# Two pointwise layers in plain float32 instead of three float32r terms, and other slots for them

## The diff under test

Layers 2 and 4 are one plain float32 matmul a block in place of three float32r ones. The high and low parts of both gates, and of the second and fourth weights, are no longer made. Layer 2 starts in slot 1 instead of 2 and takes its blocks in the order in which the convolution makes them; the convolution's gate, which overwrites the same buffer, waits for the matmul instead of for the low part. The second norm has four slots instead of three, so layers 3 and 4 stay in their slots. Layer 3 keeps its three terms.

```diff
-        PW2_AT = 2
+        PW2_AT = 1
         LN2_AT = PW2_AT + TAIL // 2
-        FFN_AT = LN2_AT + 3
-        LN1_AT = LN2_AT - 1 + TAIL
+        FFN_AT = LN2_AT + 4
+        LN1_AT = FFN_AT + TAIL - 4
...
# GpSimd
-                    k = i - PW2_AT
-                    if tail and k < TAIL // 2 - 2:
-                        for j in (2 * k + 4, 2 * k + 5):
-                            tail_lo(gate[:, j * N:(j + 1) * N], gate_hi_ready, (b - 1) * TAIL + j, j % 4,
-                                    gate_parts)
...
-                    if tail and conv and 0 <= j - 1 < TAIL:
-                        tail_lo(gate2[:, (j - 1) % 2, :], gate2_hi_ready, (b - 1) * TAIL + j - 1,
-                                2 + (j - 1) % 2, gate2_parts)
...
# TensorE
-            def pw2_block(b, j):
-                if j >= 2:
-                    pe.wait_ge(x2_ready, b * TAIL + j - 1)
+            def pw2_block(b, k):
+                j = block_at(k)
+                if k >= 2:
+                    pe.wait_ge(x2_ready, b * TAIL + k - 1)
...
-                pe.wait_ge(gate_parts, b * TAIL + j + 1)
-                three_terms(bank[3 + j % 2], w2_part, part[:, j % 4, :, :]).then_inc(pw2_done, 1)
+                nc.tensor.matmul(bank[3 + k % 2][:, :], wbd2_b[:, :], gate[:, j * N:(j + 1) * N], start=True,
+                                 stop=True).then_inc(pw2_done, 1)
...
-                    pe.wait_ge(gate2_parts, n - 1)
+                    pe.wait_ge(gate2_ready, n - 1)
...
-                    three_terms(bank[3 + j % 2], w4_part, part[:, 2 + j % 2, :, :]).then_inc(pw4_done, 1)
+                    nc.tensor.matmul(bank[3 + j % 2][:, :], wbd4[:, :], gate2[:, j % 2, :], start=True,
+                                     stop=True).then_inc(pw4_done, 1)
...
-                    if tail and i == FFN_AT:
+                    if tail and i == LN2_AT + 3:

                         pe.wait_ge(ln2_ready, b)
...
-                            pe.wait_ge(w2_ready, 3 * b)
+                            pe.wait_ge(w2_ready, b)
...
# ScalarE: gate_hi (four calls ahead, then two a slot) and the part of gate2 in ffn_block are gone
-                act.wait_ge(x2_ready, b * TAIL + (TAIL if j < 2 else j + 1))
+                act.wait_ge(x2_ready, b * TAIL + TAIL)
...
# VectorE
                 if tail and half == 0:
-                    dve.wait_ge(gate_parts, (b - 1) * TAIL + at + 1)
+                    dve.wait_ge(pw2_done, (b - 1) * TAIL + i + 1)
...
-                    dve.wait_ge(gate2_parts, n - 1)
+                    dve.wait_ge(pw4_done, n - 1)
...
-                        dve.wait_ge(w2_ready, 3 * b - 2)
-                        nc.vector.tensor_copy(w2_part[:, 0, :], wbd2_b[:, :]).then_inc(w2_ready, 1)
-                        dve.wait_ge(w2_ready, 3 * b - 1)
-                        nc.vector.tensor_tensor(w2_part[:, 1, :], wbd2_b[:, :], w2_part[:, 0, :],
-                                                ALU.subtract).then_inc(w2_ready, 1)
```

More of the change, by code:

```diff
@@ L100, in build @@
         t_out = sb("t_out", [P, 2, 2, N])
-        part = sb("part", [P, 4, 2, N], F32R)
+        part = sb("part", [P, 2, 2, N], F32R)
         tapped = gate[:, PAIRS * BAND:PAIRS * BAND + 9 * P].rearrange("p (t o) -> p t o", t=9)
@@ L169, in build @@
         wsca = sb("wsca", [P, P])
-        w2_part = sb("w2_part", [P, 2, P], F32R)
         w3_part = sb("w3_part", [P, 2, P], F32R)
-        w4_part = sb("w4_part", [P, 2, P], F32R)
         col = sb("col", [P, 16])
@@ L259, in build @@
         w2_ready = sem("w2_ready")
-        gate_hi_ready = sem("gate_hi_ready")
-        gate_parts = sem("gate_parts")
         x2_hi_ready = sem("x2_hi_ready")
         x2_parts = sem("x2_parts")
-        gate2_hi_ready = sem("gate2_hi_ready")
-        gate2_parts = sem("gate2_parts")
         pw2_done = sem("pw2_done")
@@ L637, in split_lo, with x2_lo @@
                 pool.wait_ge(split_done, q * len(PIECES) + piece + 1)
[L639 to L644, removed]
+            def x2_lo(b, j):
+                n = b * TAIL + j
+                pool.wait_ge(x2_hi_ready, n + 1)
+                pool.tensor_tensor(part[:, j % 2, 1, :], res[:, j * N:(j + 1) * N], part[:, j % 2, 0, :],
+                                   ALU.subtract).then_inc(x2_parts, 1)
+                pool.wait_ge(x2_parts, n + 1)
             for piece in range(len(PIECES)):
@@ L650, in batch @@
                 for i in range(SLOTS):
-                    k = i - PW2_AT
-                    if tail and k < TAIL // 2 - 2:
-                        for j in (2 * k + 4, 2 * k + 5):
-                            tail_lo(gate[:, j * N:(j + 1) * N], gate_hi_ready, (b - 1) * TAIL + j, j % 4,
-                                    gate_parts)
[L656 to L659, removed]
+                    if tail and 0 <= i - FFN_AT + 1 < TAIL:
+                        x2_lo(b - 1, i - FFN_AT + 1)
                     following = (b, i // BLOCKS + 1) if i < SPLIT_AT else (b + 1, 0)
@@ L879, in _ @@
             pe.wait_ge(pads_zeroed, 1)
[L881 to L885, removed]
-            def pw2_block(b, j):
-                if j >= 2:
-                    pe.wait_ge(x2_ready, b * TAIL + j - 1)
+            def pw2_block(b, k):
+                j = block_at(k)
+                if k >= 2:
+                    pe.wait_ge(x2_ready, b * TAIL + k - 1)
                 elif not (isinstance(b, int) and b == 0):
-                    pe.wait_ge(sum_ready, b * TAIL - 1 + j)
-                pe.wait_ge(gate_parts, b * TAIL + j + 1)
-                three_terms(bank[3 + j % 2], w2_part, part[:, j % 4, :, :]).then_inc(pw2_done, 1)
+                    pe.wait_ge(sum_ready, b * TAIL - 1 + k)
+                nc.tensor.matmul(bank[3 + k % 2][:, :], wbd2_b[:, :], gate[:, j * N:(j + 1) * N], start=True,
+                                 stop=True).then_inc(pw2_done, 1)
             def ffn_block(b, j):
@@ L935, in batch @@
                         if i == PW2_AT:
-                            pe.wait_ge(w2_ready, 3 * b)
+                            pe.wait_ge(w2_ready, b)
                         for j in range(2):
                             pw2_block(b - 1, 2 * (i - PW2_AT) + j)
-                    if isinstance(b, int) and b == 1 and i == PW2_AT:
+                    if isinstance(b, int) and b == 1 and i == PW2_AT + 1:
                         swap_first(1, EARLY, B)
@@ L1055, in ffn_block @@
                 n = b * TAIL + j
[L1056 to L1062, removed]
                 if j < TAIL:
@@ L1087, in batch @@
                 for i in range(SLOTS):
[L1088 to L1095, removed]
                     if tail and 0 <= i - FFN_AT + 1 < TAIL:
@@ L1102, in batch @@
                         gate_block(b, i)
-                    if tail and PW2_AT <= i < PW2_AT + TAIL // 2 - 2:
-                        for j in range(2):
-                            gate_hi(b - 1, 2 * (i - PW2_AT) + 4 + j)
                     if tail and i == 0:
@@ L1215, in weights_out @@
                         prep(nc.vector.tensor_copy(wbd4[lanes, own], bank[7][lanes, 3 * P + C:4 * P]))
-                    prep(nc.vector.tensor_copy(w4_part[:, 0, :], wbd4[:, :]))
-                    prep(nc.vector.tensor_tensor(w4_part[:, 1, :], wbd4[:, :], w4_part[:, 0, :], ALU.subtract))
                     dve.wait_ge(vector_landed, 16 * 22)
@@ L1439, in gate_block, with pw2_pair @@
                     accum_out=gsum[lanes, at:at + 1]).then_inc(gate_done, 1)
[L1441 to L1447, removed]
+            def pw2_pair(b, k0):
+                for k in (k0, k0 + 1):
+                    j = block_at(k)
+                    dve.wait_ge(pw2_done, b * TAIL + k + 1)
+                    if k % 4 == 0:
+                        dve.wait_ge(res_landed[k // 4], b * 32 + 32)
                     xb = res[:, j * N:(j + 1) * N]
-                    nc.vector.scalar_tensor_tensor(out=xb, in0=bank[3 + j % 2][:, :],
+                    nc.vector.scalar_tensor_tensor(out=xb, in0=bank[3 + k % 2][:, :],
                                                    scalar=col[:, BETA1:BETA1 + 1], in1=xb,
                                                    op0=ALU.mult, op1=ALU.add).then_inc(x2_ready, 1)
-                for j in (j0, j0 + 1):
-                    dve.wait_ge(x2_ready, b * TAIL + j + 1)
+                for k in (k0, k0 + 1):
+                    j = block_at(k)
+                    dve.wait_ge(x2_ready, b * TAIL + k + 1)
                     nc.vector.bn_stats(stats2[:, j, :], res[:, j * N:(j + 1) * N]).then_inc(bn2_done, 1)
@@ L1467, in gate_ffn @@
                 ins.then_inc(gate2_ready, 1)
[L1469 to L1472, removed]
             def add_ffn(b, o):
@@ L1534, in batch @@
                         add_ffn(b - 1, i - FFN_AT - 2)
-                    if tail and not conv and 0 <= i - FFN_AT - 1 < TAIL:
-                        gate_ffn_lo(b - 1, i - FFN_AT - 1)
                     if nxt and i == LN1_AT:
```

## The computation

```python
y = pw(ln2d(x, ln1_w, ln1_b), pw1_w, pw1_b)      # 64 -> 128 channels
y = dwconv3(y, dw_w, dw_b)                       # depthwise 3x3
y = y[:, :64] * y[:, 64:]                        # the gate
s = y.mean(axis=(2, 3), keepdims=True)
y = y * sigmoid(pw(s, sca_w, sca_b))
x = x + beta1 * pw(y, pw2_w, pw2_b)              # layer 2
y2 = pw(ln2d(x, ln2_w, ln2_b), pw3_w, pw3_b)     # second norm, layer 3
y2 = y2[:, :64] * y2[:, 64:]                     # the second gate
out = x + beta2 * pw(y2, pw4_w, pw4_b)           # layer 4
```

## The kernel as it stood

| what | us |
| --- | --- |
| median of 3 runs (lowest, highest) | 4492.56 (4484.49, 4501.14) |
| the profiled execution, its span | 4486.92, 4485.1 |
| one pass (2728.50 to 2899.70 us), TensorE busy in it | 171.20, 153.99 |
| GpSimd, VectorE, ScalarE busy in it | 111.77, 107.63, 104.25 |
| granted clock, as a share: layers 3 and 4 (2742.60 to 2829.50), the rest to 2899.70 | 1.00, 0.93 |
| the three float32r matmuls of one layer-2 block, from its first to the next block's first (2852.24 to 2852.94) | 0.70 |
| the last 105 us (4380 to 4485): TensorE, VectorE, ScalarE busy | 66.78, 81.26, 59.90 |

### Profiler output for the unedited kernel

How to read it: one execution, slowest core, us unless ns; L and a number is a source line. 1 busy time by engine, 2 the same in 40 slices (tenths; PEclk the granted TensorE clock), 3 DMA queues, 4 the chain that set the end, 5 groups by cost and what they waited for, 6 DMA issues and landing times.

```text
span 4485.1 us, 132672 instructions
## 1 busy us (share of the span) xinstructions
PE 4117.9 (92%) x49856; PEld 3278.2 (73%) x49856; DVE 3141.9 (70%) x5386; ACT 2486.5 (55%) x3782; POOL 2059.2 (46%) x1621
## 2 busy tenths in 40 slices
PE   5999999999999998999899889898888989898996
PEld 4999999999999985666666666666666666666663
DVE  7778888888888884666566566656666566666667
ACT  2555555555555543466576476575575575565665
POOL 3111111111111113576576566666666666666753
PEclk9999999999999998999999999999999999999996
DMA  1344444444444446453453453453452543543532
GB/s 40 84 122 125 124 126 126 126 124 124 125 124 126 126 118 142 113 127 89 100 130 83 102 126 88 101 128 79 113 125 65 129 103 87 119 106 81 132 89 56
DMA packets 366414, 488.09 MB, mean 109 GB/s; under 512 B 30048, under 2 KB 292448, under 8 KB 341600
## 3 DMA queue, kind: packets, MB, share of 16 engines
q1 hardware_dynamic: 362928, 484.73, 43.8%
q10 hardware_dynamic: 3248, 0.24, 0.0%
HBM read 350.65 MB, written 134.22 MB: 108 GB/s over the span
## 4 chain that ended last, share of the span: by engine, by line
PE 66%; POOL 10%; ACT 9%; issue 9%; DVE 6%; ACTq 0%; POOLq 0%; DMA 0%; DVEq 0%; SPq 0%
PE bank L697 18%; PE bank L868 12%; PE bank L852 10%; PE bank L689 10%; PE bank L682 8%; POOL part L642 5%; POOL split L634 4%; PE bank L909 3%; ACT t_gate L1069 3%; ACT rawc L1024 2%; PE bank L883 2%; ACT t_out L1074 1%; PE bank L885 1%; PE bank L884 1%; ACT part L1051 1%
## 5 line engine op out<-in xcount | busy, mean ns | idle before, releaser
L868 PE MATMUL bank<-split,w_hi 128*128 128x512 f32 x4608 | 1215.9, 409 | 0.5 <-issue 0.5
L987 ACT ACTIVATE res<-bank 128x512 f32<-128x512 f32 x1024 | 556.1, 595 | 804.4 <-PE bank L689 804.4
L868 PEld LDWEIGHTS bank<-split,w_hi 128*128 128x128 f32 x4608 | 841.6, 192 | 170.6 <-issue 0.9
L1436 DVE SCALAR_TENSOR_TENSOR gate<-bank,col_o,t_gate 64x512 f32<-64x512 f32 x512 | 379.4, 743 | 806.7 <-ACT t_gate L1032 802.6
L601 POOL TENSOR_TENSOR res<-res,rawc 128x512 f32<-128x512 f32 x256 | 266.0, 1039 | 1356.0 <-DMA res<-in_x 1154.9
L634 POOL TENSOR_TENSOR split<-rawc,split 64x640 fp32r<-64x640 f32 (+1 forms) x512 | 773.6, 1511 | 225.0 <-DVE split L1425 176.9
L697 PE MATMUL bank<-t_out,res 128*64 128x68 f32 x24576 | 844.5, 225 | 2.5 <-DVE res L1251 2.5
L689 PE MATMUL bank<-t_out,res 64*128 64x134 f32 x8192 | 838.6, 282 | 5.3 <-DVE res L1233 5.3
L1032 ACT ACTIVATE t_gate<-bank,col_o 64x512 f32<-64x512 f32 x512 | 350.5, 685 | 883.6 <-PE bank L868 874.6
L697 PEld LDWEIGHTS bank<-t_out,res 128*64 128x64 f32 x24576 | 771.7, 137 | 68.4 <-DVE res L1251 2.8
L642 POOL TENSOR_TENSOR part<-gate,part 128x512 fp32r<-128x512 f32 x496 | 652.6, 1316 | 334.4 <-ACT part L1043 247.7
(11 more groups left out here) (150 smaller groups left out, 4069.7 us busy)
## 6 DMA issues: line engine op xcount, KB each, us to landing
rawc<-l_out SPq DMA_DIRECT2D x192, 576.0 KB, 7.5
res<-in_x SPq DMA_DIRECT2D x256, 256.0 KB, 3.0
l_out<-res SPq DMA_DIRECT2D x256, 256.0 KB, 2.3
stage<-l_out SPq DMA_DIRECT2D x512, 128.0 KB, 2.9
res<-l_out SPq DMA_DIRECT2D x128, 512.0 KB, 6.9
out_y<-t_out SPq DMA_DIRECT2D x256, 256.0 KB, 3.1
rawc<-l_out SPq DMA_DIRECT2D x64, 544.0 KB, 7.1
stage<-in_L_conv_pw_w ACTq DMA_DIRECT2D x4, 32.0 KB, 3.3
```

Source lines behind the costliest of these rows:

```text
L868: mm = nc.tensor.matmul(acc[:, :], w_hi[:, t, :], window(slice(0, P), i % 2, t), start=False, stop=(t == 8), skip_group_check=True)
L987: nc.scalar.activation(z[:, par, c, :, :].rearrange("p m u -> p (m u)"), bank[(1, 5)[par] + c][:, :], ACT.Copy, scale=SLOPE).then_inc(z_sc ...
L1436: nc.vector.scalar_tensor_tensor(out=gate[lanes, at * N:(at + 1) * N], in0=CONV_BANKS[i % 4][0:C, :], scalar=col_o[0:C, 2:3], in1=t_gate[: ...
```

## A guess before measuring

TensorE was taken to set the pace, busy 154.0 of 171.2 us a pass. 17.6 - 6.1 - 1 = 10.5 us a pass, 158 in fifteen, plus about 5 in the last: 4492.6 - 163 = about 4330 us, between 4295 and 4385.

## Measured

New time over old: 0.9512, so faster.

The changed kernel takes 4271.26 us (median of 4 runs, 4270.2 to 4276.82) against 4489.9 us before in the same comparison: a ratio of 0.9512, with a 95% interval of 0.9492 to 0.9533. That is 219 us less.

What follows compares the result with a forecast made beforehand.

Steps and rivals of the forecast that it cites:

- the right main cause: In the fifteen convolving passes, waits for GpSimd and VectorE, caused by splitting operands, were said to take most of TensorE's unused time.
- its sum of TensorE's lost time in a pass: In a convolving pass: 13.4 us of waits with small ones, plus about 4.2 us of slower matmuls; together 17.6 us.
- The term for the removed waits: In each convolving pass, waits for the convolution's split, low parts and third weights should go, with slower matmuls: 17.6 us.
- The third weights' wait: In each convolving pass, TensorE's 3.3 us wait for the split third weights should be hidden.
- the given reason: The fourth slot for the second norm should hide the 3.3 us wait for the split third weights.
- The price of plain float32: In layers 2 and 4, 0.89 us a block against 0.70, so 0.19 more; 32 blocks, 6.1 us a pass.
- The new and remaining waits: Layer 2's earlier start puts the sigmoid's table load right before the second weights' wait; 1 us a pass kept.
- The last pass: Without a convolution, its ScalarE and VectorE chain stays; the weights' split and a few waits are worth about 5 us.

## Review

### Why the prediction was wrong

It named the right direction and the right main cause, but came to 163 us where 219 were measured. The step that failed is its sum of TensorE's lost time in a pass: it counted only the waits for operands and put the stand of TensorE at the edge of the loop over the passes at nothing, though the trace had it. That stand was worth 62 to 66 us, more than the whole miss of 56.

**The main cause of the gain: the gates' low and high parts stood between TensorE and its work.** With these parts and those of the second weights made again, the gates' parts waited for again, and the matmuls and slots of the change kept, the kernel took 4437.46 us in place of 4271.26: 166 of the 219 us. In that run TensorE waits 3.8 us a pass for the convolution's split, which is behind the parts in GpSimd's queue, 3.0 us for low parts of the second gate ahead of layer 4's matmuls, and 2.4 us (1.3 in the change) for the second weights; behind the long waits the matmuls go slower, at 3.34 to 3.57 us in place of 2.38 or 1.98.

**What the prediction missed: the loop's edge, 60 to 67 us.** Passes 2 to 14 are a hardware loop with 12 jumps back. Before, TensorE stood for 2.4 to 5.2 us ahead of the first matmul behind each jump, and behind nine of the twelve the next 18 matmuls took 3.8 to 4.2 instead of 2.38 us. The profile calls nine of these waits "issue", since nothing that it shows released them, and puts three down to VectorE's gate. The prediction gave them no term; the pass whose waits it added up (13.4 us) had one of 3.2 us, and its sum leaves it out. It goes with the fetching of instructions: DMA queue q8 moved 51 instruction packets per 1000 us before and none after. The kernel before with 99 unused instructions ahead of its loop, and nothing else changed, took 4433.86 us (ratio to before 0.9862, 0.9837 to 0.9887; 62 to 66 us less), without the gap and without the packets. The changed kernel with unused instructions outside its loop took 4331.62 us, 60 us more than without them, with both. All eight kernels that were traced agree: where the loop's body touches 8 blocks of 256 instructions of TensorE's program the gap is there, and where it touches 7 it isn't. The change took 64 instructions out of the body and moved its start, so that it fell into 7. This part of the gain is owed to layout. The splits have nothing to do with it, and the kernel before could have had it alone.

The Trainium skill, Runtime: NRT & Kernel Launch, "Instruction fetch mechanics", says that TensorE's instruction memory holds 128 KiB, 2048 instructions, and is refilled in blocks of 16 KiB, 256 instructions. The trace agrees on the block (0.90 MB in 55 packets). By that page of the Trainium skill an estimate of the limit is 8 blocks in all, which with one block fetched ahead leaves 7 for a body; the seven and eight of the runs fit it. The same page of the Trainium skill also says that a taken branch whose target is not in the current window of two pages forces a DMA fetch of the target page before execution can continue; here the jump back over a body of 1631 instructions in 7 blocks needed no q8 packet, so the measurement differs.

**The term for the removed waits was right in kind.** 17.6 us a pass were to go (13.4 of waits, 4.2 of slower matmuls behind them). Of the waits it named, those for the convolution's split (4.8 us) and for the third weights (3.3) are gone, and those for low parts are 0.9 us in place of 4.7; only the small one for the norm's result stayed, and it grew.

**The third weights' wait went, though the given reason doesn't hold.** The prediction credited the fourth slot that the change gives to the second norm. With three slots again there was no wait for them, and with the parts made again there was none either. What the two runs share with the change, and not with before, is that layer 2 ends one slot earlier. Then the small bias matmuls come in slot 12 and not 13, and an even slot's convolution block has 18 matmuls of low terms in addition to its nine (from 2660.02 to 2664.6 us, 4.6 us, against 2.3 for an odd one), which is time for VectorE to split the weights. VectorE also had them ready sooner: before, 6.1 us after the start of the bias matmuls, with a 1.56 us copy for the convolution's split ahead of them in its queue; with three slots again, 4.9 us after it, with that copy behind them. That this is the reason was read from the traces and not tried by itself. (The change with three slots for the norm was slower, 4353.64 us, by another wait: VectorE began each pass 3.5 us later and held up the second weights. Why is open.)

**The price of plain float32 was close.** 0.19 us a block was predicted. Measured are 0.86 against 0.70 us in layer 2 and 0.95 against 0.80 in layer 4: 0.16 and 0.15, so 5.0 us a pass in place of 6.1.

**The new and remaining waits were put too low.** The prediction kept 1 us a pass; it is 4.0: 1.3 for the second weights, as foreseen, 1.3 for the norm's result (0.65 before), 0.9 for layer 3's parts and 0.5 for the second gate. So a pass gained 17.6 - 5.0 - 4.0 = 8.6 us beside the edge. The trace has from the first pass's start to the last convolution matmul 2662.5 us before and 2464.2 after; less the 62 to 66 for the edge that is 132 to 136 us in fifteen passes, 8.8 to 9.1 each, where 10.5 were predicted. So without the edge, and by the profiled executions, the whole change is worth 151 to 155 us (3.9 of them ahead of the first pass), and not 163.

**The last pass gained 14.5 us, not 5.** From the last convolution matmul to the end it was 111.7 us and is 97.2. No run tried this part by itself.

The parts of the 219 us, by runs: the kernel before, moved so that its loop touches 7 blocks, 62 us less than before; the change with the parts put back is within 4 us of that (4437.46 and 4433.86), so that the dearer matmuls and what the change gives beside the parts (no wait for the third weights, shorter waits for the splits) about cancel; and without the parts, 166 us less. Together that is 224 us; the kernel before alone ranged from 4481 to 4506 us in these comparisons.

### What to carry to other kernels

When a helper engine makes operands for the pacing engine, price its whole queue: what stands behind the parts there is delayed too, and each wait is paid a second time in slower matmuls. Read every idle stretch of the pacing engine, those without a releaser above all; one of some 4 us in each turn of a loop was worth 1.4% of this kernel. Check, too, that the waits that are summed are all the waits of the list. Where a change alters a loop's length or the code ahead of it, compare the packets of the instruction queues before and after: a gain or loss may be one of layout, which some unused instructions ahead of the loop will show (99 here).

### What the runs showed of the hardware that was not expected

A loop body of 1695 TensorE instructions that touched 8 blocks of 256 instructions cost 2.4 to 5.2 us of standing still at each of its 12 edges (47.8 us in all), and 14.6 us of slower matmuls behind nine of them, with 9 packets of 16.4 KB fetched in each turn (2171 to 2342 us: 9, 2342 to 2513: 9). Moved by 99 instructions, to 7 blocks, the same body had no such stand and fetched nothing from 2500 to 3500 us. The limit was tried with bodies of 1631 to 1713 instructions only. VectorE, too, begins each looped pass about 3.0 us after it ended the one before (6.5 us in one kernel), in all of these kernels.
